# Transposes ahead of a chunk's last down products, a first loop turn that runs no chunk, and a GpSimd drain in every pass

### What does this kernel compute?

```python
def reference(x, adj, ..., L0_ffn_gate_w, L0_ffn_w1, L0_ffn_w2):
    x = x + _L0_gnn_ref(_layernorm(x, axis=-1), adj, ...)      # quantized graph layer, 2048 nodes x 512
    x = x + _L0_ffn_ref(_layernorm(x, axis=-1)[None], L0_ffn_gate_w, L0_ffn_w1, L0_ffn_w2)[0]
    return x

# _L0_ffn_ref: 8 experts, D = 512, F = 2048, at most 640 tokens an expert, float32
    expert_input = jnp.einsum('tec,td->ecd', sec_mask, tokens)
    h = jax.nn.relu(jnp.einsum('ecd,edf->ecf', expert_input, w1))
    expert_output = jnp.einsum('ecf,efd->ecd', h, w2)
    out = jnp.einsum('tec,ecd->td', combine_weights, expert_output)
```

### What does the change do?

Three things on two engines. On TensorE the transposes (`turned`) and the tests that choose them move from the start of a chunk to just before its last `down`, and the registers of the next chunk are set there too; `up` and the first three `down` lose a wait each. The transposes of the first pass's rows become the first turn of the loop, which jumps past all chunk copies to `first_rows`; the 256-column copy now comes first in the code. Each copy of the chunk now holds its own copy of `turned`. On GpSimd the drain that stood once between the loop and the last scatters now stands at the top of each turn of the loop.

```diff
             with pool.Fori(1, n_pass) as p:
+                nc.gpsimd.drain()
                 for c in range(NSEG):
                     scatter(p, c)
...
                 with pool.If(p + 1 < n_pass):
                     gather(p + 2)
                     pool.nop()
-            nc.gpsimd.drain()
             for c in range(NSEG):
                 scatter(n_pass, c)
...
             def up(q, i, w, x_hi, x_lo):
                 pe.wait_ge(lo_ready, SPLIT_0 + 2 * FC * q + 2 * i + 1)
-                pe.wait_ge(hl_ready, FC * q + i + 1)
...
             def down(q, i, w):
-                pe.wait_ge(lo_ready, SPLIT_0 + 2 * FC * q + 2 * i + 2)
+                if i == FC - 1:
+                    pe.wait_ge(lo_ready, SPLIT_0 + 2 * FC * q + 2 * i + 2)
...
+            def turned(p):
+                with pe.If_lt(part_no, 2):
+                    with pe.If_eq(part_no, 0):
+                        wait_apart(pe, fin_ready[2], p + 1, pe_tick)
+                        final(0)
+                        wait_apart(pe, gathered[0], 16 * (p + 2), pe_tick)
+                        rows_turned(0)
+                    with pe.Else():
+                        wait_apart(pe, xt_lo, NSEG * (p + 1) + 1, pe_tick)
+                        final(1)
+                        wait_apart(pe, fin_ready[0], p + 1, pe_tick)
+                        wait_apart(pe, gathered[1], 16 * (p + 2), pe_tick)
+                        rows_turned(1)
+                    pe.nop()
+                with pe.Else():
+                    with pe.If_eq(part_no, 2):
...
+                        rows_turned(2)
+                        wait_apart(pe, xt_lo, NSEG * (p + 1) + 2, pe_tick)
+                        final(2)
+                    with pe.Else():
+                        wait_apart(pe, xt_lo, NSEG * (p + 2), pe_tick)
+                        pe.reg_mov(tokens, tokens_next)
+                    pe.nop()
...
-            def chunk(p, j, q, w, x_hi, x_lo):
-                pe.wait_ge(xt_lo, NSEG * (p + 1))
+            def chunk(w):
...
                 down(q, 2, w)
+                turned(p)
+                pe.reg_mov(chunk_no, q + 1)
+                pe.reg_mov(pass_no, (q + 1) // NC)
+                pe.reg_mov(part_no, (q + 1) % NC)
                 down(q, 3, w)
...
+            def first_rows():
...
+                for c in range(NSEG):
+                    pe.wait_ge(gathered[c], 16)
+                    if c == 2:
+                        pe.wait_ge(xt_lo, 1)
+                    rows_turned(c)
...
+            with pe.Fori(0, n_turns):
+                with pe.If_lt(tokens, WIDTHS[0] + 1):
+                    chunk(WIDTHS[0])
+                with pe.Else():
+                    with pe.If_lt(tokens, T + 1):
+                        narrowest(1, len(WIDTHS) - 1)
                     with pe.Else():
-                        wait_apart(pe, fin_ready[2], p + 1, pe_tick)
-                        final(0)
-                        wait_apart(pe, gathered[0], 16 * (p + 2), pe_tick)
-                        rows_turned(0)
+                        first_rows()
                     pe.nop()
...
-            with pe.Fori(0, n_pass * NC) as qc:
-                p, j = qc // NC, qc % NC
-                turned_between(p, j)
-                n_tok = pe.snap(tokens)
...
-                widest(0, len(WIDTHS) - 1)
```

More of the change, by code:

```diff
@@ L1295, in down, with fresh_sums @@
                 last.then_inc(y_done, 1)
-            def fresh_sums(p, j):
-                with pe.If(j == 0):
+            chunk_no = pe.alloc_register("chunk_no")
+            pass_no = pe.alloc_register("pass_no")
+            part_no = pe.alloc_register("part_no")
+            n_turns = pe.alloc_register("n_turns")
+            tokens = pe.alloc_register("tokens")
+            tokens_next = pe.alloc_register("tokens_next")
+            def fresh_sums(p):
+                with pe.If_eq(part_no, 0):
                     pe.wait_ge(yt_act, 2 * p + 2)
@@ L1306, in fresh_sums, with x_part @@
                     pe.nop()
-            def chunk(p, j, q, w, x_hi, x_lo):
-                pe.wait_ge(xt_lo, NSEG * (p + 1))
+            def turned(p):
+                with pe.If_lt(part_no, 2):
+                    with pe.If_eq(part_no, 0):
+                        wait_apart(pe, fin_ready[2], p + 1, pe_tick)
[11 more added lines that the diff above has]
+                    with pe.If_eq(part_no, 2):
+                        wait_apart(pe, fin_ready[1], p + 1, pe_tick)
+                        wait_apart(pe, gathered[2], 16 * (p + 2), pe_tick)
+                        rows_turned(2)
[6 more added lines that the diff above has]
+            def chunk(w):
+                q, p = pe.snap(chunk_no), pe.snap(pass_no, min_val=0, max_val=E + MAX_OVER - 1)
+                def x_part(part):
+                    return lambda k, w: xT[:, bass.ds(p % 2, 1), part, k, 0:w].rearrange("p a n -> p (a n)")
+                x_hi, x_lo = x_part(0), x_part(1)
                 up(q, 0, w, x_hi, x_lo)
                 up(q, 1, w, x_hi, x_lo)
-                fresh_sums(p, j)
+                fresh_sums(p)
                 down(q, 0, w)
@@ L1317, in chunk @@
                 down(q, 2, w)
+                turned(p)
+                pe.reg_mov(chunk_no, q + 1)
+                pe.reg_mov(pass_no, (q + 1) // NC)
+                pe.reg_mov(part_no, (q + 1) % NC)
                 down(q, 3, w)
[L1320 to L1324, removed]
+            def first_rows():
+                pe.wait_ge(tab_ready, 1)
+                pe.reg_load(tokens, tab_i[0:1, 2, 0:1])
+                n_pass = pe.value_load(tab_i[0:1, 3, 0:1], min_val=E, max_val=E + MAX_OVER)
+                pe.reg_mov(n_turns, n_pass * NC + 1)
+                for c in range(NSEG):
[3 more added lines that the diff above has]
+                    rows_turned(c)
+                pe.wait_ge(prob_ready, 1)
+                pe.wait_ge(xt_lo, 2)
+                nc.tensor.transpose(prob_ps, prob, ident[:]).then_inc(prob_done, 1)
+                pe.wait_ge(xt_lo, NSEG)
+                pe.nop()
@@ new lines, in narrowest @@
+            def narrowest(a, b):
+                if a == b:
+                    chunk(WIDTHS[a])
+                    return
+                mid = (a + b - 1) // 2
+                with pe.If_lt(tokens, WIDTHS[mid] + 1):
+                    narrowest(a, mid)
+                with pe.Else():
+                    narrowest(mid + 1, b)
+                pe.nop()
+            pe.reg_mov(tokens, 2 * T)
+            pe.reg_mov(tokens_next, 2 * T)
+            pe.reg_mov(n_turns, E * NC)
+            pe.reg_mov(chunk_no, 0)
@@ L1325, in turned_between @@
+            pe.reg_mov(pass_no, 0)
+            pe.reg_mov(part_no, 0)
+            with pe.Fori(0, n_turns):
+                with pe.If_lt(tokens, WIDTHS[0] + 1):
+                    chunk(WIDTHS[0])
+                with pe.Else():
+                    with pe.If_lt(tokens, T + 1):
+                        narrowest(1, len(WIDTHS) - 1)
                     with pe.Else():
-                        wait_apart(pe, fin_ready[2], p + 1, pe_tick)
-                        final(0)
-                        wait_apart(pe, gathered[0], 16 * (p + 2), pe_tick)
@@ L1357, in _ @@
-            nc.tensor.transpose(prob_ps, prob, ident[:]).then_inc(prob_done, 1)
-            tokens = pe.alloc_register("tokens")
-            pe.reg_mov(tokens, HALF)
-            with pe.Fori(0, n_pass * NC) as qc:
-                p, j = qc // NC, qc % NC
-                turned_between(p, j)
-                n_tok = pe.snap(tokens)
[L1365 to L1378, removed]
-                widest(0, len(WIDTHS) - 1)
+            n_pass = pe.snap(pass_no)
```

### What does the profiler show before the change?

One profiled execution on the slowest core, in us unless ns is written; L12 is line 12 of the kernel. 1 busy time (PEld: TensorE's weight loads), 2 busy tenths in 40 slices (PEclk: granted clock), 3 DMA queues, 4 the chain that ended last, 5 costly groups with the idle time before them and its releaser, 6 DMA issues.

```text
span 663.9 us, 13601 instructions
## 1 busy us (share of the span) xinstructions
PE 597.0 (90%) x4240; PEld 555.6 (84%) x4241; DVE 412.0 (62%) x866; ACT 296.8 (45%) x577; POOL 135.4 (20%) x186
## 2 busy tenths in 40 slices
PE   1699999999972799999999999999999999999992
PEld 1478778888861799999999999999999999999991
DVE  7997686666764356666666566656555666565541
ACT  1788363333211345444544455444444544454430
POOL 3200121101014301001600520420241060060032
PEclk9999999999985799999999999999999999999997
DMA  8604495455112434543554455444463366344211
GB/s 320 251 1 191 149 321 191 179 190 191 48 64 60 158 126 157 202 196 138 200 229 165 160 194 229 180 175 148 192 243 142 146 225 238 142 166 189 86 36 36
DMA packets 21399, 110.45 MB, mean 166 GB/s; under 512 B 5101, under 2 KB 5117, under 8 KB 10752
## 3 DMA queue, kind: packets, MB, share of 16 engines
q1 hardware_dynamic: 12816, 89.15, 35.6%
q0 software_dynamic: 8560, 21.01, 9.0%
HBM read 100.30 MB, written 13.64 MB: 172 GB/s over the span
## 4 chain that ended last, share of the span: by engine, by line
PE 79%; DVE 7%; issue 7%; ACT 3%; DMA 1%; POOL 1%; POOLq 1%; DVEq 0%; SPq 0%; ACTq 0%
PE row_acc L1282 30%; PE y_acc L1293 28%; PE row_acc L1146 11%; PE y_acc L1093 2%; PE y_acc L1140 2%; PE tp L1264 2%; PE tp L1272 2%; ACT hi L469 1%; DVE bn L682 1%; PE row_acc L1083 1%; PE tp L1130 1%; DVE lo L628 1%; DMA fb<-gnn_weight 1%; DVE fb L742 1%; PE tp L1104 1%
## 5 line engine op out<-in xcount | busy, mean ns | idle before, releaser
L1282 PE MATMUL row_acc<-S,hi 128*128 x1024 | 201.2, 293 | 21.1 <-issue 20.9
L1293 PE MATMUL y_acc<-fr,hi 128*128 128x256 f32 (+3 forms) x1024 | 196.4, 288 | 0.0
L1282 PEld LDWEIGHTS row_acc<-S,hi 128*128 128x128 f32 x1024 | 163.1, 192 | 28.6 <-issue 28.6
L796 DVE TENSOR_TENSOR lo<-raw,hi 128x512 fp32r<-128x512 f32 x256 | 165.4, 687 | 2.7
L1293 PEld LDWEIGHTS y_acc<-fr,hi 128*128 128x128 f32 x1024 | 161.2, 190 | 0.0
L1282 PE MATMUL row_acc<-S,lo 128*128 x512 | 148.1, 289 | 0.0
L1293 PE MATMUL y_acc<-fr,lo 128*128 128x256 f32 (+3 forms) x512 | 147.2, 287 | 0.0
L526 ACT ACTIVATE hi<-raw 128x512 fp32r<-128x512 f32 x256 | 146.3, 623 | 0.0
L1049 DVE SCALAR_TENSOR_TENSOR fr<-row_acc,fr 128x320 fp32r<-128x320 f32 x128 | 62.7, 489 | 129.6 <-ACT fr L605 129.6
L605 ACT ACTIVATE fr<-row_acc 128x320 fp32r<-128x320 f32 x128 | 56.1, 438 | 166.6 <-PE row_acc L1282 165.9
L1282 PEld LDWEIGHTS row_acc<-S,lo 128*128 128x128 f32 x512 | 98.2, 192 | 0.0
(11 more groups left out here) (194 smaller groups left out, 534.5 us busy)
## 6 DMA issues: line engine op xcount, KB each, us to landing
raw<-experts SPq DMA_DIRECT2D x64, 1024.0 KB, 6.0
raw<-adj_tiles SPq DMA_DIRECT2D x16, 1024.0 KB, 5.6
out_rows<-fb POOLq DMA_DIRECT2D x16, 256.0 KB, 2.4
xn_rows<-x POOLq DMA_DIRECT2D x16, 256.0 KB, 2.3
x<-x_rows SPq DMA_DIRECT2D x3, 1024.0 KB, 10.4
fb<-gnn_weight SPq DMA_DIRECT2D x2, 512.0 KB, 4.9
x<-x_rows SPq DMA_DIRECT2D x2, 512.0 KB, 6.6
fb<-xn_rows,idx_g POOLq DMA_INDIRECT x24, 6.1
```

What stands on the lines that cost most here:

```text
L796: v.tensor_tensor(piece(lo, slot, j), piece(raw, item % RING, j), piece(hi, slot, j).bitcast(F32), ALU.subtract).then_inc(lo_ready, 1)
L1282: last = mm(row_acc[i % 2][:, 0:w], a[:, 0, at:at + P], b(k, w), start=(k == 0 and m == 0), stop=(k == KD - 1 and m == 2))
L1293: last = mm(y_acc[k][:, 0:w], a[:, 1, at:at + P], b[:, i % 2, 0:w], start=False, stop=False, skip_group_check=True)
```

### How long did it take before?

| what | value |
|---|---|
| time, median of 3 | 665.81 us (665.25 to 667.21) |
| time of the profiled execution | 665.54 us |
| its span | 663.9 us |
| PE busy | 597.0 us, 90% |
| DVE busy | 412.0 us, 62% |
| ACT busy | 296.8 us, 45% |
| POOL busy | 135.4 us, 20% |
| chain that ended last | PE 79%, DVE 7%, issue 7% |
| instruction queue q8, whole execution | 12 packets, 0.20 MB |
| the same, 209 to 220 us | 4 packets, 0.07 MB |
| the same, 400 to 645 us | none |

### What was expected?

The prediction took TensorE to bound the expert layer and removed stretches where nothing computes: 665.8 - 6 (end) - 4 (boundaries) - 3 (start) = 653 us, range 645 to 660 us.

### What happened to the run time?

Faster: a run takes 3.2% less time than it did.

The changed kernel takes 644.76 us (643.68 to 645.31, 4 runs) against 665.9 us of the kernel before on the same chip. The ratio is 0.968, with a 95% interval from 0.966 to 0.970: faster by 21 us. The time lies just under the predicted range of 645 to 660 us.

A forecast was written before the change was run, and what follows sets the result against it.

The forecast's parts named there:

- The boundaries: Between chunks, TensorE loses 10.6 us at 27 boundaries; testing while the last down's matmuls are queued saves 4 us.
- The end: Last three scatters wait behind GpSimd's drain; with the drain in the loop the first starts near 652.3 us, saving 6 us.
- The start: Before the first chunk, TensorE idles 9.63 us on a code jump; hiding it behind the wait for gathered rows saves 3 us.
- way to slower: TensorE's longer loop leaves instruction memory; 31 further turns each fetch for 3 us, +93 us, about 749 us; chance of slower 0.07.

### Why was the prediction right in direction and too small?

**Main cause.** The kernel became faster by 21 us mainly because TensorE no longer runs dry between chunks. The tests and branches for the next chunk used to run when nearly all matmuls were done; now the last 12 matmuls of the chunk, 1.44 us of work, are queued first. Putting the transposes, their tests and the next chunk's register moves back behind the last down products, and nothing else, brought the time back to 665.8 us (ratio 1.001 to the kernel before). That kernel kept the gains at the start and at the end, and a long gap for fetching code, 9.8 us with slow matmuls behind it, made up for them.

**The boundaries, the step that failed.** The prediction took 4 us off for the boundaries between chunks, out of the 10.6 us of idle time that it read there. Measured from the two traces it was 18.1 us. Two things were mis-sized. First, what there was to win: 10.6 us is the idle time in the matmuls' own row, and the end of a pipelined matmul is drawn there about 0.16 us after the next one could start (0.28 us long, one every 0.12 us). The row of the weight loads had 18.5 us at 31 boundaries before. The same can be read from starts: one boundary had its last matmul at 377.57 us and the next at 378.70 us, 1.13 us apart where 0.12 us is usual, and only 0.84 us of that is marked idle. Second, the share: the prediction kept more than half, as some tests remain behind the queued matmuls. The loop's branch and the tests for the width do remain there, but they run while the 12 matmuls are worked off and cost next to nothing: in the weight-load row 9.3 us are left, 8.6 us of them the new gap at 324.8 us, so 0.7 us at ordinary boundaries.

Part of that is order inside the moved piece. With the three register moves alone put back behind the last down the time was 649.1 us, 4.4 us more: the cover of 12 matmuls is nearly used up, and what more is put behind them counts. Cheaper tests have a small share: with the transposes, tests and moves at the old place, a pass of 256 columns took 51.0 us, against 51.5 us before and 49.2 us after the change; a pass of 272 columns took 55.8 us, against 53.7 and 51.6 us. The seven waits a chunk that were left out had no share: with them back the kernel took 648.3 us, but seven of eight passes kept their length within 0.2 us, and what was longer lay ahead of the first chunk, where one instruction packet more was fetched.

**The end, right.** The prediction took 6 us off for the drain, which no longer stands between GpSimd's loop and the last scatters. The first of these stood 7.36 us behind VectorE's start on their results before and 1.68 us after, 5.7 us less; the stretch behind the last down became 5.3 us shorter, and with the drain put back after the loop the kernel took 649.2 us, 4.5 us more. In the loop the drain has no cost that shows: its seven runs took 6.6 to 9.7 us each while GpSimd still waited 235 us in all for finished rows.

**The start, read rightly in part, and sized too small.** The prediction read the 9.63 us of idle time ahead of the first chunk as a jump into code that was not there, expected the first loop turn to hide it behind the wait for the gathered rows, and took 3 us off. The first chunk started 7.5 us earlier, 0.4 us of it won ahead of the loop. The fetch was shorter than the 10 us assumed: the first transposes started 1.11 us behind the landing of their rows. And the turn is not the main payer. With the first rows transposed ahead of the loop, and the 256-column copy still first in the code, the first chunk started with no long gap ahead of it, a gap of 3.8 us came at its end instead, and the time was 646.7 us. So the turn is worth about 2 us, and the rest goes with the order of the copies, which the prediction did not count; that order was not put back by itself.

**The new gap, not foreseen.** A gap of 8.4 us with instruction packets beside it appeared at 324.8 us, at the end of the first 272-column chunk, and the lower clock after it cost 2.3 us more. The queue fits a fetch that ends it: the last packet ends at 333.2 us, and TensorE goes on at 333.26 us. The prediction's way to slower was a loop too long for the instruction memory, with a fetch at each of 31 further turns, 749 us. That did not come: behind this gap the queue has no packet to the end of the program. Start and new gap together, the code's new shape gave 7.5 + 0.9 us and took 10.7 us: about 2 us lost. Leaving out a copy of the chunk that is never run cut the gap to 3.9 us, with one packet fewer, and the time to 639.2 us.

The Trainium skill, page "Runtime: NRT & Kernel Launch", section "Instruction fetch mechanics", says that a taken branch out of the window of code at hand waits for a fetch by DMA. The traces agree as far as they go: instruction packets of about 16 KB lie beside the gap of 9.6 us before and the gap of 8.4 us after.

The sum, from the traces: 7.5 us at the start, 18.1 us at the boundaries, 0.9 us of clock in the first up products and 5.3 us at the end, less 10.7 us for the new gap, is 21.1 us. The errors of the prediction, 14 us too little at the boundaries, 4.5 us too little at the start and a new gap of 10.7 us not seen, partly cancelled; that 644.8 us lies so near the predicted range is luck.

What stays open: which part of TensorE's code is fetched when, and why the gap comes at the first jump from the 272-column copy to the loop's end though that end had run in the first turn. The runs show that the gap changes with what code lies in the loop (9.8, 8.4 and 3.9 us), and also by 1 us with no change of that code at all (8.4 and 7.4 us), but not the rule behind it.

### What carries over to other kernels?

On an engine that queues work, put everything that decides what comes next, tests, branches, register arithmetic, small side work, ahead of the last block of long instructions, not behind it; here that was worth 18 us of 666, and three register moves on the wrong side cost 4 us. Size such a gap by the distance between instruction starts, or by the weight-load row, since the matmul row draws over part of it. Copies of a loop's body can have a price even where they never run: one less was worth 5.6 us here, 4.2 us by ratio to the kernel before.

### What did the runs show that was not expected?

- The length of a gap at a first long jump varied between 3.8 and 9.8 us. At the first 272-column chunk it was 8.4 us with the change, 7.4 us with the same TensorE code in another kernel, 7.2 us with more waits in each copy, 3.9 us with one copy less, 9.8 us with the transposes behind the last down; differences of 1 us are chance.
- Such a gap is paid twice: the granted clock was 0.54 for 5.4 us after it, and two up products took 5.53 us instead of 3.27 us. Behind the gap of only 3.9 us they took as long, 5.80 us.
- A drain of GpSimd behind six indirect DMAs took 12.6 us, and ended 8.6 us after the last of them was off the engine; in the loop its seven runs took 6.6 to 9.7 us.
